# A decoder layer with routed experts: rows split into fp16 parts ahead of the transposition, 71 lots in place of 72

**Profiler page.** One profiled execution on the slowest core, in us unless ns is written; L12 is line 12 of the kernel. 1 busy time (PEld: TensorE's weight loads), 2 busy tenths in 40 slices (PEclk: granted clock), 3 DMA queues, 4 the chain that ended last, 5 costly groups with the idle time before them and its releaser, 6 DMA issues.

```text
span 1214.6 us, 24812 instructions
## 1 busy us (share of the span) xinstructions
PE 955.6 (79%) x8007; PEld 770.2 (63%) x8008; DVE 846.3 (70%) x1296; ACT 439.4 (36%) x959; POOL 741.0 (61%) x531
## 2 busy tenths in 40 slices
PE   7983189878887887758788527999999999999940
PEld 4541178777876877746566426777777777777730
DVE  5899999998998998516888793444444444444435
ACT  3675233333333333415555422222222222323315
POOL 3564789999999999710000026666666666666522
PEclk9997598998999998869999768999999999999985
DMA  3361102112121111257667221222222232222236
GB/s 99 81 120 39 39 26 62 53 55 64 44 65 43 65 65 43 86 223 259 221 207 264 104 74 46 45 46 43 46 43 44 43 47 44 44 43 43 30 67 232
DMA packets 70136, 100.46 MB, mean 83 GB/s; under 512 B 9312, under 2 KB 51872, under 8 KB 69152
## 3 DMA queue, kind: packets, MB, share of 16 engines
q1 hardware_dynamic: 52816, 76.86, 20.4%
q0 software_dynamic: 16128, 18.93, 9.8%
q10 hardware_dynamic: 1152, 4.19, 0.8%
HBM read 73.96 MB, written 26.38 MB: 83 GB/s over the span
## 4 chain that ended last, share of the span: by engine, by line
PE 44%; DVE 21%; issue 16%; POOL 11%; DMA 4%; ACT 3%; DVEq 0%; SPq 0%; POOLq 0%; ACTq 0%
PE psum L746 17%; PE psum L754 11%; DVE mid L1366 7%; PE psum L756 5%; POOL mid L1116 5%; PE psum L674 2%; PE psum L617 2%; PE psum L597 2%; PE psum L738 2%; DVE arena L1513 1%; ACT arena L1044 1%; PE psum L648 1%; PE psum L600 1%; DMA sum_dram<-arena,mid 1%; DMA out<-arena 1%
## 5 line engine op out<-in xcount | busy, mean ns | idle before, releaser
L617 PE MATMUL psum<-consts,mid 128*128 128x128 f32 x2176 | 279.4, 295 | 85.9 <-POOL mid L1116 85.9
L617 PEld LDWEIGHTS psum<-consts,mid 128*128 128x128 f32 x2176 | 274.3, 210 | 97.3 <-issue 52.1
L746 PE MATMUL psum<-arena 128*128 128x128 f16 x3456 | 290.8, 220 | 4.0 <-issue 3.6
L746 PEld LDWEIGHTS psum<-arena 128*128 x3456 | 242.7, 98 | 75.9 <-issue 8.8
L1116 POOL TENSOR_TENSOR mid<-arena 128x2304 f32<-128x2304 f32 (+1 forms) x62 | 240.6, 3902 | 11.3 <-POOL arena L1108 7.9
L754 PE MATMUL psum<-arena 128*128 x576 | 218.1, 380 | 5.0 <-DVE arena L1665 1.2
L1207 POOL DMA_INDIRECT sum_dram<-arena,mid x72 | 142.8, 1983 | 45.2 <-issue 24.1
L1674 DVE SCALAR_TENSOR_TENSOR arena<-psum,arena 128x256 f32<-128x256 f32 x72 | 34.8, 484 | 189.7 <-ACT arena L1016 163.6
L756 PE MATMUL psum<-arena 128*128 x576 | 157.0, 273 | 0.0
L1366 DVE TENSOR_TENSOR mid<-psum,arena 128x4352 f32<-128x4352 f32 x32 | 149.7, 4678 | 1.0 <-issue 0.7
L1373 DVE TENSOR_REDUCE psum<-mid 128x272 f32<-128x4352 f32 x32 | 150.0, 4686 | 0.0
(11 more groups left out here) (196 smaller groups left out, 1410.3 us busy)
## 6 DMA issues: line engine op xcount, KB each, us to landing
arena<-w_t SPq DMA_DIRECT2D x64, 256.0 KB, 2.9
arena<-w_t SPq DMA_DIRECT2D x16, 1024.0 KB, 10.3
arena<-x SPq DMA_DIRECT2D x32, 128.0 KB, 2.1
arena<-x_dram SPq DMA_DIRECT2D x8, 512.0 KB, 5.0
arena<-ctx_t SPq DMA_DIRECT2D x8, 512.0 KB, 5.9
arena<-ctx SPq DMA_DIRECT2D x8, 512.0 KB, 6.4
x_dram<-mid SPq DMA_DIRECT2D x8, 512.0 KB, 3.3
arena<-sum_dram SPq DMA_DIRECT2D x8, 512.0 KB, 4.9
```

The costliest lines, as they stand in the source:

```text
L617: last = nc.tensor.matmul(psum[:, u, c * P:(c + 1) * P], products[half][:, w, c * P:(c + 1) * P], ident, start=(a + w == 0 and c == 0), st ...
L746: last = nc.tensor.matmul(dst, block_of(w, e, 0, c * F + j * P, P), x[:, u, c * P:(c + 1) * P], start=(k == 0 and c == 0), stop=(k == 2 an ...
```

**Timings so far.**

| what | us |
|---|---|
| median of three runs (1216.6 to 1220.08) | 1216.67 |
| the profiled execution's own time | 1216.64 |
| its span in the trace | 1214.6 |
| TensorE busy | 955.6 |
| VectorE busy | 846.3 |
| GpSimd busy | 741.0 |
| ScalarE busy | 439.4 |
| first transposition of expert rows starts at | 734.4 |
| last transposition of expert rows starts at | 1151.9 |

**Reference program.**

```python
def _L0_ffn_ref(x, router_w, expert_w1, expert_w2):
    xf = x.reshape(-1, 256)
    scores = xf @ router_w.T
    top_v, top_i = jax.lax.top_k(scores, 2)
    routing_w = jax.nn.softmax(top_v, axis=-1)
    out = jnp.zeros_like(xf)
    for e in range(8):
        w_e = jnp.sum(jnp.where(top_i == e, routing_w, 0.0), axis=-1)
        h = jax.nn.gelu(xf @ expert_w1[e].T, approximate=False)
        out = out + h @ expert_w2[e].T * w_e[:, None]
    return out
```

**Patch.** The gathered rows themselves are split by ScalarE and VectorE, one lot ahead; TensorE turns both parts by matmuls with an fp16 identity as the moving operand, into one PSUM bank of 512 values; ScalarE copies the bank to SBUF as fp16. The number of lots is the bound `(8192 + 8 * 127) // 128 = 71`; the last three are written out behind the loop. Some semaphores of the routing are merged into one, which frees names for the new ones.

```diff
+LOTS = (TOP * T + N_EXP * (P - 1)) // P
...
             def transpose_rows(s, v, i):
-                pe.wait_ge(rows_loaded[v], 16 * i + 16)
-                for c in range(C):
-                    last = nc.tensor.transpose(psum[:, v % 2, c * P:(c + 1) * P], rows[:, v, c * P:(c + 1) * P], ident)
+                pe.wait_ge(rows_low, s + 1)
+                for k, half in enumerate((rows_hi, rows_lo)):
+                    for c in range(C):
+                        last = nc.tensor.matmul(psum[:, v % 2, k * E + c * P:k * E + (c + 1) * P],
+                                                half[:, v % 2, c * P:(c + 1) * P], ident16, start=(k == 0 and c == 0),
+                                                stop=(k == 1 and c == C - 1), skip_group_check=True)
                 last.then_inc(rows_t_done, 1)
...
                 if e_up is not None:
-                    pe.wait_ge(rows_low, s)
+                    pe.wait_ge(rows_t_copied, s)
...
-            with pe.Fori(2, SLOTS // 4) as i:
+            with pe.Fori(2, LOTS // 4) as i:
                 four_lots(i)
-            word = load_word(SLOTS // 2 - 1)
-            products(SLOTS, 0, expert(word, 1), expert(word, -1))
-            products(SLOTS + 1, 1, None, expert(word, 0))
-            products(SLOTS + 2, 0, None, expert(word, 1))
+            last = LOTS // 4
+            word = load_word(2 * last + 1)
+            for v in range(3):
+                s = 4 * last + v
+                transpose_rows(s, v, last)
+                products(s, v % 2, expert(word, v - 3), expert(word, v - 5))
+            products(LOTS, 1, expert(word, 0), expert(word, -2))
+            products(LOTS + 1, 0, None, expert(word, -1))
+            products(LOTS + 2, 1, None, expert(word, 0))
...
+            def split_rows(s, v, i):
+
+                act.wait_ge(rows_loaded[v], 16 * i + 16)
+                nc.scalar.activation(rows_hi[:, v % 2, :], rows[:, v, :], ACT.Copy, scale=2.0 ** X_BITS).then_inc(rows_high, 1)
+
+            def lot(s, v, i, more=True):
                 u = v % 2
                 act.wait_ge(rows_t_done, s + 1)
-                nc.scalar.activation(rows_hi[:, u, :], psum[:, u, 0:E], ACT.Copy, scale=2.0 ** X_BITS).then_inc(rows_high, 1)
+                nc.scalar.activation(rows_t[:, u, :], psum[:, u, :], ACT.Copy).then_inc(rows_t_copied, 1)
+                if more:
+                    split_rows(s + 1, (v + 1) % 4, i + 1 if v == 3 else i)
...
             def fetch_rows(s, v):
                 if s >= 4:
-                    pool.wait_ge(rows_t_done, s - 3)
+                    pool.wait_ge(rows_low, s - 3)
...
+            def split_rows(s, v):
+
+                dve.wait_ge(rows_high, s + 1)
+                nc.vector.scalar_tensor_tensor(rows_lo[:, v % 2, :], rows[:, v, :], 2.0 ** X_BITS, rows_hi[:, v % 2, :], ALU.mult,
+                                               ALU.subtract).then_inc(rows_low, 1)
+
+            def lot(s, v, i, more=True):
                 u = v % 2
-                dve.wait_ge(rows_high, s + 1)
-                nc.vector.scalar_tensor_tensor(rows_lo[:, u, :], psum[:, u, 0:E], 2.0 ** X_BITS, rows_hi[:, u, :], ALU.mult,
-                                               ALU.subtract).then_inc(rows_low, 1)
+                if more:
+                    split_rows(s + 1, (v + 1) % 4)
```

More of the change, by code:

```diff
@@ L254, in decoder_layer @@
         rows_lo = next_low("experts", 2, E // 2).bitcast(F16)
+        rows_t = next_low("experts", 2, E).bitcast(F16)
+        ident16 = next_low("experts", P // 2).bitcast(F16)
         hid = next_low("experts", 2, F)
@@ L430, in decoder_layer @@
         gates_made = sem("gates_made")
-        chosen_made = sem("chosen_made")
         picked_made = sem("picked_made")
@@ L436, in decoder_layer @@
         lots_step = sem("lots_step")
[L437 to L440, removed]
+        spot_step = sem("spot_step")
         spot_back = sem("spot_back")
@@ L448, in decoder_layer @@
         rows_t_done = sem("rows_t_done")
+        rows_t_copied = sem("rows_t_copied")
+        ident_half = sem("ident_half")
         rows_high = sem("rows_high")
@@ L577, in load_sums @@
                 sp.dma_start(sum3[:, v], sum_group[g].rearrange("(p t) e -> p t e", p=P)).then_inc(y_loaded[v], 16)
-            sp.wait_ge(y_added, 16 * SLOTS)
+            sp.wait_ge(y_added, 16 * LOTS)
             for g in range(TILES // QT):
@@ L729, in _ @@
             pe.wait_ge(w_low_made, 2 * N_EXP)
+            pe.wait_ge(ident_half, 1)
             def block_of(w, e, k, at, n):
@@ L743, in up @@
                 dst = psum[:, 2 + 2 * u + j // 4, j % 4 * P:(j % 4 + 1) * P]
-                for k, (w, x) in enumerate(((w_high, rows_hi), (w_high, rows_lo), (w_low, rows_hi))):
+                for k, (w, x) in enumerate(((w_high, 0), (w_high, E), (w_low, 0))):
                     for c in range(C):
-                        last = nc.tensor.matmul(dst, block_of(w, e, 0, c * F + j * P, P), x[:, u, c * P:(c + 1) * P],
+                        last = nc.tensor.matmul(dst, block_of(w, e, 0, c * F + j * P, P), rows_t[:, u, x + c * P:x + (c + 1) * P],
                                                 start=(k == 0 and c == 0), stop=(k == 2 and c == C - 1))
@@ L998, in _ @@
             nc.scalar.activation(top_v[:, 1, :], top_v[:, 1, :], ACT.Exp).then_inc(gap_exp, 1)
-            def lot(s, v, i):
+            def split_rows(s, v, i):
+                act.wait_ge(rows_loaded[v], 16 * i + 16)
+                nc.scalar.activation(rows_hi[:, v % 2, :], rows[:, v, :], ACT.Copy, scale=2.0 ** X_BITS).then_inc(rows_high, 1)
+            def lot(s, v, i, more=True):
                 u = v % 2
                 act.wait_ge(rows_t_done, s + 1)
-                nc.scalar.activation(rows_hi[:, u, :], psum[:, u, 0:E], ACT.Copy, scale=2.0 ** X_BITS).then_inc(rows_high, 1)
+                nc.scalar.activation(rows_t[:, u, :], psum[:, u, :], ACT.Copy).then_inc(rows_t_copied, 1)
+                if more:
+                    split_rows(s + 1, (v + 1) % 4, i + 1 if v == 3 else i)
                 if past(s, 3):
@@ L1031, in _ @@
             nc.scalar.activation(gates_t[0:TOP * TILES, :], psum[0:TOP * TILES, 3, 0:P], ACT.Copy).then_inc(gates_copied, 1)
+            nc.scalar.activation(ident16, ident, ACT.Copy).then_inc(ident_half, 1)
             act.wait_ge(routed, 1)
[L1033 to L1037, removed]
+            split_rows(0, 0, 0)
+            quads(act, LOTS // 4 * 4, lot, 8)
+            for v in range(3):
+                lot(4 * (LOTS // 4) + v, v, LOTS // 4, more=v < 2)
+            result_beside(LOTS - 3, 0, LOTS // 4)
+            gelu(LOTS - 1, 0)
+            result_beside(LOTS - 2, 1, LOTS // 4)
+            result_beside(LOTS - 1, 2, LOTS // 4)
             def norm3(g, u, v):
@@ L1208, in send @@
                                              compute_op=ALU.add).then_inc(y_added, 16)
-            for s in range(SLOTS + 8):
-                if s < SLOTS:
+            for s in range(LOTS + 8):
+                if s < LOTS:
                     fetch_rows(s, s % 4)
@@ L1213, in _ @@
                     send(s - 8, s % 4)
-                if 4 <= s < SLOTS + 4:
+                if 4 <= s < LOTS + 4:
                     fetch_gates(s - 4, s % 4)
@@ L1549, in _ @@
                                          count[:, 0:N_EXP].unsqueeze(1).unsqueeze(1).to_broadcast([P, TOP, TILES, N_EXP]),
-                                         ALU.is_equal), chosen_made, 1)
+                                         ALU.is_equal), spot_step, 1)
             nc.vector.tensor_tensor(picked, chosen[:, 0], chosen[:, 1], ALU.add).then_inc(picked_made, 1)
@@ L1589, in _ @@
             done(nc.vector.tensor_tensor(placed, chosen, place.unsqueeze(1).to_broadcast([P, TOP, TILES, N_EXP]), ALU.mult),
[L1590 to L1595, removed]
+                 spot_step, 2)
+            done(nc.vector.tensor_reduce(spot, placed, op=ALU.add, axis=AX.X), spot_step, 3)
+            done(nc.vector.tensor_copy(spot_i[:, 0], spot), spot_step, 4)
+            nc.vector.tensor_scalar(spot_i[:, 1], spot_i[:, 0], P.bit_length() - 1, None, ALU.logical_shift_right).then_inc(spot_step, 1)
+            dve.wait_ge(spot_step, 5)
+            done(nc.vector.tensor_scalar(spot_i[:, 0], spot_i[:, 0], P - 1, None, ALU.bitwise_and), spot_step, 6)
             flat = "p k t -> p (k t)"
@@ L1677, in _ @@
             dve.wait_ge(routed, 1)
[L1678 to L1682, removed]
+            split_rows(0, 0)
+            quads(dve, LOTS // 4 * 4, lot, 8)
+            for v in range(3):
+                lot(4 * (LOTS // 4) + v, v, LOTS // 4, more=v < 2)
+            result_out(LOTS - 3, 0, LOTS // 4)
+            split_hidden(LOTS - 1, 0)
+            result_out(LOTS - 2, 1, LOTS // 4)
+            result_out(LOTS - 1, 2, LOTS // 4)
             def finish(g, u, v):
```

**Effect.** The kernel needs nearly the same time, 0.4% less.

The kernel after took 1211.99 us (median of nine runs, 1210.2 to 1214.96) beside 1217.35 us for the kernel before: a ratio of 0.996, 95% interval 0.9946 to 0.9973, or 3.3 to 6.6 us less. In a second set of runs the same kernel came to 0.9969 (0.9956 to 0.9982).

The account below looks back on a forecast made before the run. The prediction took TensorE to bound the kernel where the change acts. The dropped lot and word load save 6.1 us and the start costs 1.4 us: 4.7 us less, 1212.0 us, range 1208.5 to 1215.0 us.

Parts of the forecast that it names:

- the 72nd lot: End of the expert stage: leaving this lot out takes 5.49 us and a 0.65 us stall off the path, together 6.1 us.
- 5.49 us of TensorE for a lot: Expert stage: eight blocks of products at 0.66 us plus 0.21 us for the two fp32 transposes.
- a word loaded behind the loop: Behind the expert loop: the extra load of the experts' word, which stalled TensorE by 0.65 us, leaves the path.
- The tail of sends stays as it is: End of the expert stage: the tail of sends was forecast unchanged.
- the price of the start: Before the first up product: split, split, transposition, copy, split, split in a row add an estimated 1.4 us, once.
- the steady state stays: Expert loop: little change; four fp16 matmuls take 0.22 us against 0.21 us, with ScalarE's and VectorE's work hidden.
- The rival: Transposition in each lot: four fp16 matmuls cost 0.1 us more than the fp32 pair; 71 lots lose 7 us, about 1219 us.

**Why the prediction was right, and where its steps were off.**

The forecast was 1212.0 us and the time 1211.99 us, with 0.996 to 0.997 as the ratio in two sets. That the two agree so closely is luck: the sum came out through two terms that missed in opposite directions, and in the traces the expert stage gave only 3.0 of the 4.7 us by which the spans differ, while 2.2 us lay ahead of it, where the traces scatter by more than that.

- The main cause of the gain is the 72nd lot that is no longer run. With 71 lots in place of 72 as the only change, the kernel took 1208.69 us beside 1215.85 us, a ratio of 0.9933 (0.9919 to 0.9948). The forecast for this term was 6.1 us: 5.49 us of TensorE for a lot and 0.65 us for a word loaded behind the loop. The 5.49 us were summed from eight blocks of products and one transposition and are low: 64 lots took 383.07 us, 5.99 us each. TensorE sits idle for nearly 0.6 us ahead of every fourth lot, where the loop turns and a word is loaded, and the first block of some turns takes 1.0 us in place of 0.66 us. The traces give 6.5 us on TensorE (29.89 to 23.42 us from the 69th lot's transposition to ScalarE's share of the third lot from the end) and 1.1 us more, as GpSimd issued the last send 0.71 us behind the landing of the one ahead in place of 1.83 us. "The tail of sends stays as it is" was wrong by that 1.1 us; by the runs with only this change the term is 6.3 to 9.9 us.
- The step that was off most is the price of the start, where rows now pass through the split ahead of the transposition. The forecast was 1.4 us, once, for the longer chain of split, transposition, copy and split ahead of the first up product. That chain cost just this: the first up product starts 8.40 us behind the start of the first gather, and did 6.98 us behind it before. But the start as a whole, to the fifth lot, went from 21.66 us to 26.61 us. With the new split and all 72 lots the kernel took 1222.23 us beside 1215.85 us, 3.3 to 7.2 us more. What the forecast left out is TensorE's idle time at the end of the first up product, with no wait that the profile can name, 2.8 us, and a slower second up product, 5.03 us in place of 3.91 us, at a granted clock of 0.66 of full speed in place of 1.00. That the clock alone made it slower is not shown: with gathers moved, the same product took 4.44 us at 1.00. The stalls came back at the same place in a second trace and in one with 24 small matmuls put ahead of the stage, and moved when the first gathers of gates were moved. With the first up product held back by 1.95 us they shrank to 0.50 us and the fifth lot came no later. Their mechanism is not settled.
- The forecast that the steady state stays was right: 64 lots took 383.07 us before and 382.72 us after. Four fp16 matmuls between two lots put 0.34 us there, the fp32 pair 0.32 us. The rival, 0.1 us more per lot and 1219 us, did not come about.

So the split ahead and the fp16 transposition brought nothing here: TensorE's time per lot stayed, the splitting that they move ahead of the transposition was off the path before too, and their start costs 5.0 us against the trace of before and 3.3 us against that of the old transposition with 71 lots, whose own start took 23.36 us. With the old transposition and 71 lots the kernel is 3.7 us faster than after (1208.69 us beside 1212.36 us on the same chip). The split ahead and the fp16 transposition were changed together in every run, so which of them brings the stalls is not shown.

**What to carry to other kernels.**

A change made of two parts is judged by its parts: here one alone gave 7.2 us and the other alone took 6.4 us, and the net hides both. Here TensorE bound the steady state, and a stage moved ahead showed only in the fill, the stretch until the pipeline runs in full turns. Such a fill is priced from the first gather to the first full turn, with TensorE's idle time and granted clock in it, and not from the chain of waits alone: the chain was 1.4 us, the fill 5.0 us. A pair of single traces is compared stretch by stretch from a common event, since here the start of the first gather, behind nearly unchanged code, differed by up to 5.3 us between traces.

**What was not expected of the hardware.**

TensorE sat idle for 0.4 to 1.2 us at a time, in the midst of a run of matmuls whose waits had all been met, 2.7 to 2.9 us in all in five of the six traces with the new split. Padding its program by 24 matmuls left the stalls where they were; moving four gathers of GpSimd moved them from the first up product to the turn of the fourth lot; starting the first up product 1.95 us later left 0.50 us of them. The last of the serial sends was issued 1.83 us behind the landing of the one before it in the two traces with 72 lots, and 0.71 us in the six with 71.
